# Graph attention on one core: the adjacency of blocks 1 to 5 in transfers of one row tile by 2048 columns

**Trace summary.** The page is one execution under the profiler, slowest core; times in us unless marked ns, Lnnn a source line. Parts: engine busy times, 40 slices in busy tenths (PEclk is TensorE's granted clock), DMA queues, the critical chain, the costliest instruction groups (busy, mean ns, idle before and its releaser), DMA issues.

```text
span 690.1 us, 23466 instructions
## 1 busy us (share of the span) xinstructions
PE 612.5 (89%) x10438; PEld 609.2 (88%) x10438; DVE 554.7 (80%) x903; ACT 575.5 (83%) x587; POOL 332.2 (48%) x368
## 2 busy tenths in 40 slices
PE   0127999999999999999999999999897999799993
PEld 0027999999999999999999999999887999799992
DVE  6796999888887988888888888887757888578885
ACT  4108899999996999799989999799879999699940
POOL 4979994269733834375336523563134633401002
PEclk9999999999999999999999999999998999989997
DMA  9999999999999999999999999999999999999930
GB/s 177 106 116 107 107 107 107 107 107 107 107 107 107 128 107 108 128 107 107 129 107 107 107 115 121 108 107 107 128 107 107 107 108 128 107 107 107 121 44 18
DMA packets 73415, 75.02 MB, mean 109 GB/s; under 512 B 4448, under 2 KB 70368, under 8 KB 73312
## 3 DMA queue, kind: packets, MB, share of 16 engines
q0 software_dynamic: 69632, 67.13, 103.4%
q1 hardware_dynamic: 3680, 6.36, 2.8%
HBM read 272.70 MB, written 2.10 MB: 398 GB/s over the span
## 4 chain that ended last, share of the span: by engine, by line
PE 82%; DVE 9%; POOL 2%; DMA 2%; ACT 2%; issue 1%; another core or an unknown queue 0%; SPq 0%; DVEq 0%; ACTq 0%; POOLq 0%
PE acc L781 47%; PE acc L764 17%; PE turned L727 12%; PE turned L740 4%; DMA a_b<-in_L_gnn_a 2%; PE acc L825 2%; DVE seen L970 2%; DVE work L966 1%; POOL last L547 1%; DVE work L965 1%; DVE s_raw L876 1%; ACT big L671 1%; ACT last L694 0%; DVE big L232 0%
## 5 line engine op out<-in xcount | busy, mean ns | idle before, releaser
L671 ACT ACTIVATE work<-s_row,t 128x1024 int8<-128x1024 f32 x448 | 470.4, 1157 | 9.4 <-DVE work L966 7.9
L781 PE MATMUL acc<-val,work 128*128 128x130 f16 x6144 | 387.2, 220 | 0.3 <-ACT last L694 0.3
L781 PEld LDWEIGHTS acc<-val,work 128*128 128x128 fp8e5 x6144 | 362.8, 97 | 0.6 <-ACT last L694 0.4
L463 POOL DMA_DIRECT2D edges<-in_adj x256 | 184.0, 722 | 247.8 <-PE turned L727 183.4
L965 DVE TENSOR_TENSOR work<-turned,work 128x512 int32<-128x512 int32 x224 | 154.5, 690 | 81.1 <-PE turned L727 62.7
L970 DVE TENSOR_TENSOR seen<-turned,seen 128x512 int32<-128x512 int32 x256 | 174.9, 683 | 0.0
L966 DVE SCALAR_TENSOR_TENSOR work<-work,turned 128x512 int32<-128x512 int32 x224 | 151.6, 677 | 0.0
L727 PE MATMUL turned<-ident_b,edges 128*128 128x128 bf16 x1536 | 117.9, 220 | 29.0 <-DMA edges<-in_adj 23.4
L764 PE MATMUL acc<-val,work 128*128 128x130 f16 x2048 | 132.9, 223 | 0.0
L764 PEld LDWEIGHTS acc<-val,work 128*128 128x128 fp8e5 x2048 | 125.1, 99 | 0.0
L727 PEld LDWEIGHTS turned<-ident_b,edges 128*128 128x128 bf16 x1536 | 98.0, 114 | 30.3 <-issue 30.3
(11 more groups left out here) (113 smaller groups left out, 248.1 us busy)
## 6 DMA issues: line engine op xcount, KB each, us to landing
edges<-in_adj POOLq DMA_DIRECT2D x256, 256.0 KB, 46.6
h<-in_x SPq DMA_DIRECT2D x4, 512.0 KB, 6.5
last<-in_x SPq DMA_DIRECT2D x8, 256.0 KB, 8.3
out<-last SPq DMA_DIRECT2D x7, 256.0 KB, 6.1
out<-last SPq DMA_DIRECT2D x1, 160.0 KB, 3.4
out<-last SPq DMA_DIRECT2D x1, 96.0 KB, 2.1
a_b<-in_L_gnn_a SPq DMA_DIRECT2D x1, 64.0 KB, 13.5
```

Of the source, the lines that this page charges most:

```text
L463: pool.dma_start(edges[:, v, g], adj_rows[:, b, g * PAIR:(g + 1) * PAIR, v * SCOLS:(v + 1) * SCOLS]).then_inc(pair_in[v][g], 16)
L671: ins = act.activation(side[:, :, c], s_row[:, b * ROWS:(b + 1) * ROWS], ACT.Sign, bias=t[:, chunk:chunk + 1], scale=1.0)
L781: ins = pe.matmul(acc[:, bank, o:o + 2 * W], mask[:, k * P:(k + 1) * P, c], (val1, val2)[m][:, u * PAIR + c, :], start=u == 0 and c == 0 a ...
```

**Old kernel.**

| | before |
|---|---|
| median of 3 runs, us | 693.99 (693.98 to 694.68) |
| profiled execution, us | 692.15 |
| its span, us | 690.1 |
| TensorE busy | 612.5 us (89%) |
| ScalarE busy | 575.5 us (83%) |
| VectorE busy | 554.7 us (80%) |
| GpSimd busy | 332.2 us (48%) |
| transfers of adj | 256 of 256.0 KB (as written), 46.6 us from issue to landing |
| read from HBM | 272.70 MB |

**Computes.**

```python
h = maximum(layernorm(x), 0)
wh1, wh2 = h @ a[:64], h @ a[64:]
e = wh1 + wh2.T
e = where(e > 0, e, 0.2 * e)
scores = where(adj > 0, e, -9e15)
out = x + relu(softmax(scores, axis=1) @ h)
```

**Change tried.** In blocks 1 to 5 the ring of eight places counts as four wide places of eight units each. Each is filled by eight transfers of one row tile by 2048 columns, issued when all eight units of the block before are transposed, and TensorE waits for all eight transfers before the first of the eight units. Block 0 and blocks 6 and 7 keep their transfers of two row tiles by 1024 columns and their waits; the ring's layout is now one row tile by 2048 columns for all. GpSimd's work between the issues changes places: in block 1 the first wide place is issued after `pool_rest(6)`, and later `combine` comes ahead of the first one, `attend` and `normalise` behind it.

```diff
-        edges = sb("edges", [SUPERS, GTILES, PAIR, SCOLS], F8)
+        edges = sb("edges", [SUPERS // WIDE, TILES, WCOLS], F8)      # WIDE = 2, WCOLS = 2048
+        wide_in = [sem(f"wide_in{w}") for w in range(SUPERS // WIDE)]
...
+            def loads_wide(b, w):
+                pool.wait_ge(turn_done, (b - 1) * UNITS + (w + 1) * WIDE * SUB)
+                for k in range(TILES):
+                    pool.dma_start(edges[:, w, k], adj_rows[:, b, k, w * WCOLS:(w + 1) * WCOLS]).then_inc(wide_in[w], 16)
...
             pool_part(6)
-            loads(1, (0,))
             pool_rest(6)
+            loads_wide(1, 0)
             pool_part(7)
-            loads(1, (1,))
             pool_rest(7)
-            loads(1, range(2, SUPERS))
+            for w in range(1, SUPERS // WIDE):
+                loads_wide(1, w)
             pool.wait_ge(coef_ready, 4)
-            for b in range(2, NB):
-                loads(b, (0,))
-                if b == H_BLOCK + 1:
-                    normalise()
+            for b in range(2, PAIRS_FROM):
                 if b == H_BLOCK + 2:
                     pool.wait_ge(h_sum_ready, 1)
                     attend(0)
                 combine(b - 2)
-                loads(b, (1, 2))
+                loads_wide(b, 0)
+                if b == H_BLOCK + 1:
+                    normalise()
+                else:
+                    attend(b - 2)
+                loads_wide(b, 1)
                 if b == H_BLOCK + 1:
                     add_chunks()
-                else:
-                    attend(b - 2)
+                for w in range(2, SUPERS // WIDE):
+                    loads_wide(b, w)
+            for b in range(PAIRS_FROM, NB):
+                loads(b, (0,))
+                combine(b - 2)
+                loads(b, (1, 2))
+                attend(b - 2)
                 loads(b, range(3, SUPERS))
...
             def turn_unit(b, u):
                 v, w = u // SUB, u % SUB
-                if w == 0:
+                if b and u % (WIDE * SUB) == 0:
+                    pe.wait_ge(wide_in[v // WIDE], b * TILES * 16)
+                if not b and w == 0:
                     for g in range(GTILES):
-                        pe.wait_ge(pair_in[v][g], (b + 1) * 16)
+                        pe.wait_ge(pair_in[v][g], 16)
```

More of the change, by code:

```diff
@@ L42 @@
 PAIRS_FROM = 6
+WIDE = 2
+WCOLS = WIDE * SCOLS
 BANK_PAIR = [0, 1, 2, 2, 3, 3]
@@ L246, in gat_layer @@
         row_m = small[:, 96:96 + G_TILES]
-        g_edges = edges[:].rearrange("p s g c n -> p (s g c n)")[:, 0:2 * G_TILES * G_QCOLS].bitcast(BF16).rearrange(
+        g_edges = edges[:].rearrange("p s k n -> p (s k n)")[:, 0:2 * G_TILES * G_QCOLS].bitcast(BF16).rearrange(
             "p (g c n) -> p g c n", g=G_TILES // PAIR, c=PAIR)
@@ L460, in _, with load @@
         def _(pool):
[L461 to L464, removed]
+            def load(b, v):
+                for g in range(GTILES):
+                    k, o = g * PAIR, v % WIDE * SCOLS
+                    pool.dma_start(edges[:, v // WIDE, k:k + PAIR, o:o + SCOLS],
+                                   adj_rows[:, b, k:k + PAIR, v * SCOLS:(v + 1) * SCOLS]).then_inc(pair_in[v][g], 16)
+            def loads_wide(b, w):
+                pool.wait_ge(turn_done, (b - 1) * UNITS + (w + 1) * WIDE * SUB)
+                for k in range(TILES):
+                    pool.dma_start(edges[:, w, k], adj_rows[:, b, k, w * WCOLS:(w + 1) * WCOLS]).then_inc(wide_in[w], 16)
             def loads(b, supers):
@@ L716, in _, with piece_of @@
             pe.wait_ge(ident_set, 2)
+            def piece_of(v, k):
+                o = v % WIDE * SCOLS
+                return edges[:, v // WIDE, k, o:o + SCOLS].bitcast(BF16)
             def turn_unit(b, u):
                 v, w = u // SUB, u % SUB
-                if w == 0:
+                if b and u % (WIDE * SUB) == 0:
+                    pe.wait_ge(wide_in[v // WIDE], b * TILES * 16)
+                if not b and w == 0:
                     for g in range(GTILES):
-                        pe.wait_ge(pair_in[v][g], (b + 1) * 16)
+                        pe.wait_ge(pair_in[v][g], 16)
                 if b or u >= TURN_RING:
@@ L727, in turn_unit @@
                     ins = pe.transpose(turned[:, u % TURN_RING, k * P:(k + 1) * P],
-                                       edges[:, v, k // PAIR, k % PAIR, :].bitcast(BF16)[:, w:w + SUB * (P - 1) + 1:SUB],
+                                       piece_of(v, k)[:, w:w + SUB * (P - 1) + 1:SUB],
                                        ident_b[:])
@@ L734, in turn_pair @@
                 v, g = u // SUB, u % SUB
-                pe.wait_ge(pair_in[v][g], (b + 1) * 16)
+                pe.wait_ge(pair_in[v][g], (b - PAIRS_FROM + 2) * 16)
                 pe.wait_ge(turn_read, b * UNITS + u - TURN_RING + 1)
@@ L740, in turn_pair @@
                         ins = pe.transpose(turned[:, u % TURN_RING, o:o + P],
-                                           edges[:, v, g, k, :].bitcast(BF16)[:, q:q + SUB * (P - 1) + 1:SUB],
+                                           piece_of(v, g * PAIR + k)[:, q:q + SUB * (P - 1) + 1:SUB],
                                            ident_b[:])
```

**Outcome.** Slower: a run takes 0.76% more time than it did.

| | before | after |
|---|---|---|
| median, us | 694.17 (4 runs) | 699.03 (4 runs, 697.21 to 699.35) |
| ratio to before | | 1.0076, 95% interval 1.0056 to 1.0096 |
| span of the profiled execution, us | 690.1 | 695.1 |
| GpSimd's issues in blocks 1 to 5, each | 722 ns (mean of all 256) | 572 ns (mean of 160) |
| adj's transfers, median from issue to landing, us | 46.6 | 35.0 |

The medians lie 4.9 us apart. The ratio on record, 1.0076, says 0.76% slower, and its interval lies clear of 1. One of the 13 later executions of the kernel before fell into a slow state (829.39 us at a granted clock of 0.76, against 0.98 or more in the others), so ratios here are those on record for fast runs alone, which need not be quotients of the medians. The profiled executions are single ones: 692.15 us before and 697.21 us after, each some 2 us under its median.

The account below looks back on a forecast made before the run. The prediction took adj's transfers as the slower stream, with TensorE running on without such waits in blocks 6 and 7. It summed 694 + 9 (wider wait) - 3 (faster rate) = 700 us and predicted 700.5 us, range 692.5 to 704.5.

Parts of the forecast that it names:

- The main cause: End of block 5: units 24 to 31 wait for the place landing near 502.45 us, some 9 us later than before.
- Who is the slower stream: Up to block 5: transfers take 9.8 to 10.3 us a place, TensorE 9.2 us per four units, so their lead shrinks.
- Where the waits fall: The some 9 us of added waiting for transfers would be spread over the wide places of blocks 4 and 5.
- The rate: Blocks 1 to 5, 390 us or so of transfers: packets double, half a per cent to one faster, 2 to 4 us back.
- Not caught up: Blocks 6 and 7: TensorE runs on without such waits, so its lateness at the end of block 5 stays.
- The later issue: GpSimd's later issues shouldn't starve the queues: late transfers land 57 to 72 us after issue, so a backlog stands.
- The way to the other side: Longer rows 3% faster return 12 us, the 3.8 us of waits go: 690 us; faster by over 0.2% given 0.16.

**Why the prediction was right, and which of its terms were mis-sized.**

The prediction said 700.5 us, 0.94% over 694; the kernel took 699.03 us against 694.17, and the ratio of the runs was 1.0076 (interval 1.0056 to 1.0096).

**The main cause.** TensorE waits for eight transfers, 2 MB, before the first of eight units, where it waited for four and four units. With only that wait changed, on a kernel that had the late issue and the old shape of transfers, the ratio to the kernel before went from 0.9994 (692.57 us) to 1.0122 (701.78 us): 9.2 us between the medians. The prediction had it so, as some 9 us at the end of block 5: unit 24 would wait for the last place of that block, which had landed at 502.45 us, instead of starting at 492.62. With the wide wait and the transfers of before, unit 24 did start at 502.40, and the waits came to 8.65 us.

**Who is the slower stream.** The forecast that TensorE (2.29 us a unit, 73.3 us a block) gains on the transfers (about 82 us a block, 8 places at 10.3) until their lead is gone held. With the wide wait and the old shape, where the transfers set the pace, six places of block 5 took 61.76 us, 10.3 each. In the changed kernel TensorE ran from 265 to 415 us without a gap and then waited at 436.28, 456.24, 475.95 and 497.31 us, 6.8 us in all against 3.8 before.

**Where the waits fall: missed in a detail.** They were to be spread over the wide places of blocks 4 and 5. All four stand in block 5, with the longer rows and also without them; with block 5 alone put back to its old transfers, no wait for transfers was left and the kernel took 688.55 us, 0.64% less than before. The forecast let the lead run out too soon, but only their sum went into its total.

**The rate: a guess, too small for the profiled execution.** The prediction allowed half a per cent to one for rows twice as long, 2 to 4 us, and worked this out from no row. In the profiled execution the last place of block 5 came 5.1 us sooner (502.45 to 497.31), 1.3% of the 390 us, and the quiet slices show mostly 108 to 109 GB/s instead of 107. With the old shape and all else as in the changed kernel, the place came at 502.40, so the gain belongs to the transfers' shape. In the ratios of the timed runs the shape was worth 0.46%, 3.2 us, which lies within the forecast's 2 to 4. A term with no row behind it came near by luck, and which of the two sizes holds for most executions is open. The Trainium skill, "DMA: Bandwidth & Descriptors", section "Why small descriptors are slow (HBM only)", gives about three cycles per packet and 32 bytes of metadata per operation; an estimate from that page, at 32 bytes a cycle and with each row as one packet and one operation, is 132 cycles for a row of 4096 bytes of int32 and 260 for one of 8192, 1.5% less per byte. The profiled execution comes near it, with 1.3%; the 3.2 us of the timed runs would be 0.8%. Whether the length of the rows or the order in which the transfers walk through adj did it was not told apart by a run.

**Left out: the clock.** After the wait of 2.85 us the granted clock was 0.89 in the window from 490 to 505 us, at 0.50 (1.2 GHz) just behind the wait, and the next unit came 3.52 us after the last one instead of 2.29: 1.2 us more. The forecast had no such term. With it the sum closes for the two profiled executions: 9.8 for the wait, less 5.1 for the rate, less the 0.5 already waited before, plus 1.2 for the clock, is 5.4 us; the first unit behind block 5's drain came 5.25 us late (526.66 against 521.41), and the span grew by 5.0. There the rate was worth some 2 us more than the 3 of the forecast and the clock cost 1.2 that it lacked; these errors partly cancelled, so by luck the total was nearer than its terms.

**Not caught up, as forecast.** In blocks 6 and 7 TensorE is the limit: the lag was 5.25 us at their beginning and 5.29 us at the last transposes (677.12 against 671.83).

**The later issue, as forecast, starved nothing.** Issuing two places at a time, with GpSimd's new order but the old transfers and waits, left the time at 692.57 us, ratio 0.9994, and the last place of block 5 landed at 502.53. The time from issue to landing shrank in the changed kernel, to 6.7 us at the shortest, and the queue didn't run dry. TensorE lost 2.4 us to VectorE at 172 us, which the kernel before didn't, and waited some 2 us less for transfers later; the forecast had neither.

**The way to the other side** was a rate 3% higher, which was to keep the lead to the end. In the profiled execution the rate rose by 1.3%. That the mechanism is there is shown by the kernel with block 5 put back: there the faster transfers of four blocks were enough for block 5, the 3.8 us of waits for transfers went, and the first unit behind block 5's drain came 3.0 us sooner than before.

**What to carry to other kernels.**

Here a coarser wait on a stream of transfers brought no wait while the stream had a lead, and 9.2 us, about the time of the one place more, once the lead was gone; so compare the pace of the consumer with that of the stream, work out in which block the lead ends, and go back to the fine grain ahead of it. Transfers of longer rows made a stream that never paused about 1% faster (5.1 us of 390 in the profile, 3.2 in the timed runs), which is worth taking where the coarse wait costs nothing: four blocks of wide transfers with the fine waits in the fifth were 0.64% faster than none, five were 0.76% slower. A wait that the profile calls "issue" can be one for a transfer; its place in the program tells.

**What the runs showed of the hardware beside that.**

- A transfer of 256 KB (as written) in 128 rows took GpSimd less time to issue than one in 256 rows: 572 ns against 722 to 742 ns over the kernels timed here.
- A wait of TensorE can cost more than its own length, and its length alone doesn't tell. A wait of 2.85 us was followed by the lower clock and 1.2 us more (0.89 from 490 to 505 us, after), one of 2.33 us was not (1.00 in the same window, before). With the wide wait on the old transfers, waits of 2.41 and 2.36 us in block 5 were not followed by it, while one of 2.29 us was, at 1.6 us more.
